# Three spacer tiles in the SBUF layout of a gated cross-attention block with four rounds of experts

**Profile.** One profiled execution on the slowest core, in us unless ns is written; L12 is line 12 of the kernel. 1 busy time (PEld: TensorE's weight loads), 2 busy tenths in 40 slices (PEclk: granted clock), 3 DMA queues, 4 the chain that ended last, 5 costly groups with the idle time before them and its releaser, 6 DMA issues.

```text
span 464.9 us, 8783 instructions
## 1 busy us (share of the span) xinstructions
PE 451.3 (97%) x2856; PEld 354.8 (76%) x2856; DVE 366.3 (79%) x729; ACT 360.0 (77%) x742; POOL 70.0 (15%) x109
## 2 busy tenths in 40 slices
PE   8988998899999999999999999999999999999996
PEld 6665766677877788878878887888788878888885
DVE  6987989988888779767876887688768876887776
ACT  5766877497878779877987798779877887787883
POOL 7928966125000000000000000000000000000000
PEclk9999999999999999999999999999999999999999
DMA  6690000050020200400030013002200310023001
GB/s 164 199 191 15 1 6 14 1 183 2 1 91 2 91 2 2 182 1 1 25 159 1 1 49 135 0 1 80 104 0 0 119 66 1 0 69 138 24 0 45
DMA packets 12892, 25.18 MB, mean 54 GB/s; under 512 B 4615, under 2 KB 8496, under 8 KB 10800
## 3 DMA queue, kind: packets, MB, share of 16 engines
q1 hardware_dynamic: 9408, 22.23, 13.7%
q0 software_dynamic: 2784, 2.18, 2.5%
q10 hardware_dynamic: 656, 0.23, 0.2%
HBM read 22.82 MB, written 1.18 MB: 52 GB/s over the span
## 4 chain that ended last, share of the span: by engine, by line
PE 85%; DVE 7%; issue 3%; ACT 2%; POOL 1%; DMA 1%; SPq 0%; DVEq 0%; POOLq 0%; ACTq 0%
PE ps L1408 13%; PE ps L1410 13%; PE ps L1409 13%; PE ps L1395 12%; PE ps L1397 12%; PE ps L1396 12%; PE ps L1275 2%; DVE least L902 2%; PE ps L1261 1%; PE ps L1297 1%; DVE rT_sb L918 1%; PE ps L1303 1%; DMA x_sb<-in_x_dram 1%; PE ps L1362 1%; DVE below L911 1%
## 5 line engine op out<-in xcount | busy, mean ns | idle before, releaser
L953 DVE TENSOR_TENSOR h_lo<-g_sb,h_hi 128x512 fp32r<-128x512 f32 x256 | 170.1, 688 | 76.3 <-ACT h_hi L818 76.3
L811 ACT ACTIVATE g_sb<-ps,cols 128x512 f32<-128x512 f32 x256 | 174.1, 691 | 41.4 <-PE ps L1397 40.8
L818 ACT ACTIVATE h_hi<-g_sb 128x512 fp32r<-128x512 f32 x256 | 155.5, 638 | 0.0
L1408 PE MATMUL ps<-h_hi,w_hi 128*128 128x512 f32 x252 | 102.4, 406 | 0.1
L1395 PE MATMUL ps<-x_hi,w_hi 128*128 128x512 f32 x256 | 101.0, 395 | 0.0
L1397 PE MATMUL ps<-x_hi,w_lo 128*128 128x512 f32 x256 | 100.1, 391 | 0.0
L1396 PE MATMUL ps<-x_lo,w_hi 128*128 128x512 f32 x256 | 99.7, 390 | 0.0
L1410 PE MATMUL ps<-h_hi,w_lo 128*128 128x512 f32 x252 | 99.6, 395 | 0.0
L1409 PE MATMUL ps<-h_lo,w_hi 128*128 128x512 f32 x252 | 99.4, 394 | 0.0
L1408 PEld LDWEIGHTS ps<-h_hi,w_hi 128*128 128x128 f32 x252 | 47.3, 188 | 14.0 <-issue 2.7
L1397 PEld LDWEIGHTS ps<-x_hi,w_lo 128*128 128x128 f32 x256 | 48.0, 188 | 11.4
(11 more groups left out here) (126 smaller groups left out, 374.5 us busy)
## 6 DMA issues: line engine op xcount, KB each, us to landing
cwb_even<-cw_rows SPq DMA_DIRECT2D x8, 1024.0 KB, 5.4
cwb_odd<-cw_rows SPq DMA_DIRECT2D x8, 1024.0 KB, 5.0
w_hi<-in_L_ffn_W_dram POOLq DMA_DIRECT2D x2, 1024.0 KB, 10.8
w_in<-in_L_ffn_W_dram SPq DMA_DIRECT2D x1, 1024.0 KB, 5.5
x_sb<-in_x_dram SPq DMA_DIRECT2D x3, 256.0 KB, 5.4
out_dram<-xn SPq DMA_DIRECT2D x3, 256.0 KB, 2.5
ctxT<-in_ctx_dram SPq DMA_DIRECT2D x3, 115.5 KB, 5.2
v_st<-v_sb SPq DMA_DIRECT2D x14, 19.2 KB
```

The source lines that it names most:

```text
L811: nc.scalar.activation(g_sb[:, k, :], ps[:, k, :], ACT.Gelu_apprx_tanh, bias=b1_c[:, e * NF + k:e * NF + k + 1]).then_inc(gelu_done, 1)
L818: nc.scalar.activation(h_hi[:, u % 2, k, :], g_sb[:, k, :], ACT.Copy).then_inc(hi_done, 1)
L953: nc.vector.tensor_tensor(h_lo[:, u % 2, k, :], g_sb[:, k, :], h_hi[:, u % 2, k, :].bitcast(F32), ALU.subtract).then_inc(lo_done, 1)
L1408: mm(yb, w2_hi[:, w], hh, start=k == 0, stop=False)
```

**Old kernel.**

- median of 3 runs: 466.62 us (466.54 to 467.97)
- profiled execution, its own time: 466.59 us
- span in the profile: 464.9 us
- TensorE matmul (PE) busy: 451.3 us, 97%
- TensorE weight load (PEld) busy: 354.8 us, 76%
- VectorE (DVE) busy: 366.3 us, 79%
- ScalarE (ACT) busy: 360.0 us, 77%
- GpSimd (POOL) busy: 70.0 us, 15%
- mean granted TensorE clock: 0.999 of full speed

**Reference program.**

```python
x = x + tanh(g_xattn) * attention(layernorm(x), ctx_768)
cur = layernorm(x)
for r in range(4):
    logits = cur @ Wg[r] + bg[r]                    # 2048 x 4
    vals, idx = top_k(logits, 2)
    cw = sum(one_hot(idx, 4) * softmax(vals))       # 2048 x 4
    hmid = gelu(einsum('nh,ehf->enf', cur, W1) + b1)  # 128 -> 512
    y = einsum('enf,efh->enh', hmid, W2) + b2         # 512 -> 128
    cur = cur + einsum('ne,enh->nh', cw, y)
x = x + tanh(g_ffn) * cur
```

**Modification.** Three tiles that no instruction reads or writes are declared: 32 bytes in a partition ahead of the experts' weights, 128 bytes ahead of the tokens, and 96 bytes ahead of `cwb_even`. What is declared behind each of them moves up by that much: the weights by 32 bytes, the tokens by 160, and everything from `cwb_even` on by 256. No instruction is added, removed or reordered.

```diff
         wg_w = sb("wg_w", [P, ROUNDS, 32])
         lgs = sb("lgs", [P, 2, P])
+        pad_weights = sb("pad_weights", [P, 8])
         w1_hi = sb("w1_hi", [P, E * F], F32R)
         w1_lo = sb("w1_lo", [P, E * F], F32R)
...
         probT = sb("probT", [P, 2, PAIRS * BLOCKS, L])
 
+        pad_tokens = sb("pad_tokens", [P, 32])
         cur = sb("cur", [P, N])
         x_lo = sb("x_lo", [P, NC, CH], F32R)
         x_hi = sb("x_hi", [P, NC, CH], F32R)
...
         cwT = sb("cwT", [TP * E, P])
+        pad_routes = sb("pad_routes", [P, 24])
         cwb_even = sb("cwb_even", [P, 2, E, CH])
```

**Forecast.** The prediction took TensorE as the bound (85% of the chain that ended last). It summed 0 us of 356 in the expert stage and under 0.5 us in the attention stage to no change: 466.4 us, range 464.3 to 467.8.

**After the run.** New time over old: 0.9982, so close to no change.

| | before | after |
|---|---|---|
| median | 466.68 us (466.06 to 467.97, 19 runs) | 465.78 us (464.85 to 467.05, 19 runs) |
| ratio after to before | | 0.9982, 95% interval 0.9975 to 0.999 |
| profiled execution, its own time | 466.59 us | 466.68 us |
| span in the profile | 464.9 us | 464.9 us |
| mean granted TensorE clock in the profile | 0.999 | 0.996 |

The changed kernel is faster by 0.9 us, 0.18%. The two profiled executions show the same span, because the one of after lost time in the attention to a granted clock of 0.94 between 30 and 60 us, where the one of before had 1.00. So the comparison has to be made stage by stage. This is the row of that stretch, first of the kernel before, then of the kernel after: start and end in us, length, then busy time and, in brackets, number of instructions of PE, PEld, DVE, ACT and POOL, then the clock, the DMA share and GB/s.

What follows compares the result with a forecast made beforehand.

Steps and rivals of the forecast that it cites:

- its own comparison: Expert stage before: second product, aligned h tiles, 2.80 us for twelve matmuls; first, unaligned x tiles, 2.76; so 0 us gain.
- The rival: Expert stage: alignment slows the second product 0.04 us per unit, now x tiles too; 2.6 us, 469.2 us; slower 0.11.
- the weight load: Expert weights on TensorE: load of 188 ns beside a matmul starting every 230 ns, so a shorter load is mostly hidden.
- The fair chance: Expert matmuls: 1 ns shorter for each of 1536 would return 1.5 us (465.1 us); faster by over 0.3% had 0.29.
- VectorE's instructions: VectorE, aligned against unaligned tiles (688, 685, 693 ns): at most 5 ns on few instructions, beside a busy TensorE.
- the attention stage: Attention stage: score and probability tiles keep their work, so under 0.5 us.

**Why the prediction was right on the time and wrong on the reason.**

The forecast was no change, 466.4 us with a range of 464.3 to 467.8, and 0.60 for a change within 0.3%. The measured 465.78 us (ratio 0.9982, interval 0.9975 to 0.999) lies in the range and within 0.3%, but it is a real gain of 0.9 us, and it is the rest of two opposite effects of which the forecast said that there were none. That they nearly cancel was luck.

**The cause.** TensorE's pace depends on where the streamed tile starts relative to the weight tile used with it. The matmuls of 512 columns follow each other every 226 to 227 ns when both start at the same place modulo 256 bytes and no badly placed product runs just ahead, and every 232 to 234 ns on average at distances of 32, 128, 192 and 224 bytes. Before the change, tokens and weights of the first expert product were 0 apart, activations and weights of the second 32. The change moved the weights by 32 bytes, the tokens by 160 and the activations by 256, which makes the distances 128 and 0. The second product went from 2.805 to 2.736 us for its twelve matmuls, the first from 2.751 to 2.790. That is 0.069 us won and 0.039 us lost in a unit without other matmuls; units in which the router's small matmuls stand between gained less or nothing (5.79 to 5.77 us, 6.32 to 6.34), and the whole expert stage went from 365.73 to 364.65 us.

**What shows it.** With the tokens, and the gate's small tiles behind them, put 128 bytes lower than in the changed kernel, so that both distances are 0 and weights, tokens and activations are still on multiples of 128 bytes, the kernel took 460.84 us, both products 2.720 us. With weights, tokens and activations all moved up by 32 bytes, which puts weights and tokens on multiples of 128 but keeps the distances of before, it took 466.69 us, as before (ratio 1.0003), with 2.753 and 2.800 us. With the weights alone moved, by 32 bytes, the second product went from 2.805 to 2.743 us and the first from 2.751 to 2.803 (466.09 us in all). With both distances 0 and the tiles of ScalarE and VectorE that TensorE does not stream in the products moved away by 32 bytes, both products stayed at 2.720 us (460.9 us). The alignment to multiples of 128 bytes, by which the prediction judged the change, is not what counts.

**The step that failed.** The prediction took the kernel before as its own comparison: the second product streams tiles that lie on a multiple of 128 bytes and takes 2.80 us, the first streams tiles that do not and takes 2.76, so "nothing is lost to the offset there". The two durations were right, and the 0.04 us between them was the very effect. But it looked at the address of one tile for each product, when each matmul has two in SBUF. Worked out for both, the same addresses give 0 for the fast product and 32 for the slow one. The trace of before held the clue: the product with the same shape, type and number of matmuls was slower by 0.05 us, with next to no idle time of TensorE ahead of either one's matmuls. Over the whole run the profile has, as busy us, mean ns and idle us, for the second product and the first:

```profile
L1408 PE MATMUL ps<-h_hi,w_hi 128*128 128x512 f32 x252 | 102.4, 406 | 0.1
L1395 PE MATMUL ps<-x_hi,w_hi 128*128 128x512 f32 x256 | 101.0, 395 | 0.0
```

**The rival.** Its strongest way to the slower side said that aligned tiles are the slow ones, and that the tokens would join them, 0.04 us in each unit. The first product did lose 0.039 us, but not by that mechanism: with the tokens 128 bytes lower they are aligned to 128 bytes as well, and the first product took 2.720 us. The size agreed by luck. What the rival also left out is that the weights moved too, relative to the activations, which gave 0.069 us back.

**The weights.** The prediction said that the weight load, 188 ns beside a matmul that starts every 230 ns, is mostly hidden, and that a shorter load would bring little. The load did not get shorter: 188 ns before and after. Its place relative to the streamed tile still changed the pace of the matmuls. The fair chance given to 1 ns less for each of 1536 matmuls (1.5 us, 465.1 us) comes near the net effect, but as a sum of about 6 ns less and 3 ns more for each.

**What held.** VectorE's instructions kept their durations (688, 685 or 686, and 693 ns), TensorE set the end before and after (85% and 88% of the chain that ended last), and in the attention stage no effect is shown: the expert stage begins at 91.63 us before and at 91.47 us in the kernel with the tokens lower, where both had a granted clock of 1.00. The profiled run of the changed kernel began it at 92.75 us, with a granted clock of 0.94 between 30 and 60 us.

**The two reads of TensorE.** The Trainium skill, SBUF — State Buffer, "Who interferes with whom", gives TensorE two independent read ports, one for the moving operand and one for the weight load, and says that TensorE never waits on anyone. This case's traces differ from a reading of that as "the two never meet": the mean pace ran from 227 to 234 ns as the distance between the two tiles changed, with the same instructions, and the measurement decides. The Trainium skill, TensorE: Matmul & The Clock Gate, "Back-to-back issue gap", says that in a stream of loads and matmuls both together set the spacing. The traces agree in so far as moving the weights alone changed the spacing in both products, while the load kept its 188 ns.

**What stays open.** That the load running beside a matmul is what collides with its stream is argued from the distances, not shown: no run took the loads away. It fits that, with each product's own tiles 0 apart and the two products 32 bytes apart, the last matmul of each product, beside which the other product's weights are loaded, is followed after 235 and 237 ns. What lies behind the 256 bytes isn't shown either, and a period of 128 is ruled out only by the tokens at 128 (2.790 us). A distance of 64 gave 2.751 us for the first product; it was seen in one kernel, beside a slow second product, and a distance of 0 beside a slow second product gave 2.751 us too, so what 64 costs by itself is open.

**What to carry to other kernels.**

Where TensorE is the bound and alternates weight loads with long fp32r matmuls, compare the start addresses of the streamed and the weight tiles modulo 256 bytes, as a difference and not each by itself; here one spacer in front of the weights and one behind the tokens were worth 1.3% (460.84 against 466.67 us). Keep all products at one place, as a switch from one place to another costs some matmuls behind it: with each pair 0 apart but the two products 32 bytes apart the kernel took 463.67 us. Read the pace from the distance of the starts by position in the loop, as a mean duration or a total hides two effects that cancel.

**What the runs showed of the hardware that was not expected.**

- The place of two tiles in SBUF relative to each other changes the pace of 512-column fp32r matmuls from 227 to about 234 ns on average, while the durations of the weight loads (188 ns) stay the same.
- The pace has a memory. Behind a slow product the fast one needed three matmuls (233, 232, 231 ns) with a distance of 128 before it, and five to seven with changes of 32 bytes, before it ran at 226 to 227 ns. In the kernel before, the first product, 0 apart but always behind a slow one, stayed uneven over nearly all its twelve matmuls (2.751 us, against 2.720 with the second product at 0 too).
- The 24 half-width matmuls at the very end (256 columns) show no such effect. From the start of the first to that of the last they took 2.88 us before (457.36 to 460.24), 2.94 after and 2.98 with both distances 0 (451.22 to 454.20), but the pace was about 0.12 us in all three. The difference lies in one gap between the two halves, 0.18 us before (458.66 to 458.84), 0.20 after and 0.25 with both distances 0 (452.53 to 452.78). There VectorE's instruction on `contrib` started 0.76 us after TensorE's first half-width matmul (451.98 against 451.22), where it had started 0.68 us after it before (458.04 against 457.36), and the weight load of the second half waited 0.18 us for it, a wait that the profile of before does not have:

```profile
452.78 0.19 PEld L1425 LDWEIGHTS ps<-h_hi,w_hi 128*128 128x128 f32 x1 [0.18 <-DVE contrib L965]
```
